# Front pass of a sequence-mixing layer: three matmuls placed side by side in the array, and earlier layer-norm statistics

## The chip, the cores and the metric

The kernel runs on one core of one Trainium2 chip. The metric is the device time of one execution of the whole program, in microseconds (us). A core has TensorE (PE in the rows, its weight loads PEld), VectorE (DVE), ScalarE (ACT), GpSimd (POOL) and SyncE (SP, which here only issues DMAs). The engines run beside each other and are ordered by semaphores alone.

## The reference, cut to what matters

```python
x = hidden                                   # (1, 4096, 1024) float32
h = layernorm(x)                             # per token over 1024 channels
shifted = pad(h, one token)[:, :-1]
xx = shifted - h
xxx = h + xx * time_maa_x
z = tanh(xxx @ time_maa_w1)                  # 1024 -> 160 = 5 mixes x 32
mix = einsum('btfd,fdc->fbtc', z.reshape(.., 5, 32), time_maa_w2)
xw = h + xx * (time_maa_w + mix[0])
dd = tanh(xw @ time_decay_w1) @ time_decay_w2 + time_decay   # 1024 -> 64 -> 1024
w = exp(-exp(dd))                            # decay, used by the recurrence
```

After that come four projections (r, k, v, g) of h mixed with xx in the same way, a recurrence over the 4096 tokens, a group norm, a gate, an output projection, and a second layer norm with the sum of eight factor matrices. The change touches none of these.

## The kernel before, in words

The program is four phases one after the other, with a barrier of all engines between two: front_phase (the code above), streams_phase (the projections), recurrence_phase and ffn_phase. Only front_phase changes.

front_phase works on 8 windows of 512 tokens (w) and in each on 8 blocks of 128 channels (b). Block n = 8w + b is the unit of work, so there are 64. One loop over slots n = 0 to 87 is written out for every engine; in slot n an engine does the steps of several blocks of different age, in a fixed order:

- PE (line 405 on): turn(n), four transposes of the normalised x into `ps_t` (two buffers); mix(n-13), one matmul of 96 rows in the faster fp32r type into `ps_mix` (one buffer); low_rank(n-2), two float32 matmuls that accumulate over the 8 blocks, 128 columns into `ps_za` and 32 columns into `ps_zb`; decay_in(n-15), 64 columns into `ps_d`, accumulating; decay_out(n-24), 64 rows, 128 columns into one of two `ps_out`. All move 512 tokens. A float32 matmul shows as two records in the trace.
- DVE (line 237 on): mix(n-14) = prod and then xf; in the third slot of a window lows (two subtractions for the split of z); shifted(n) = xx and then xxx; and one of statistics (two bn_stats of a tile of 128 tokens), aggregate or scales of the next window.
- ACT (line 329 on): copy_h(n) from `ps_t`; in the second slot of a window finish_z (two tanh, two casts); decay(n-24) = rate and stage, two exponentials; bend, one tanh into `td`, once a window; root (a square root, which needs another activation table) and normalise (four of 128x1024) of the next window.
- SP (line 160 on): the load of x two windows ahead in slot b = 0, the store of each h block, store_z in the slot b = 2 (nine DMAs: for each of three parts the 32 rows of z that mix needs into `zw`, then rows for the later phase into the DRAM scratch `zs`), and the store of each decay block.

The order of x before a window's first turn is therefore: statistics in slots b = 0 to 3 of the window before, aggregate and root in b = 4, scales and the first normalise in b = 5, two in b = 6, the last in b = 7 behind decay on ACT. turn waits for all four normalise steps (`normal`, L410). mix waits until prod has read `ps_mix` (`prod_ready`), and in b = 0 for the three DMAs into `zw`. xx waits for copy_h of the same slot. decay waits for decay_out of the same slot. On PE, the slots 0 to 1 have only turns, mix joins in slot 13, decay_in in 15, decay_out in 24; turn ends in slot 63, low_rank in 65, mix in 76, decay_in in 78, decay_out in 87. The slots from 64 on are called the drain below.

`N_CONSTS` counts the constant loads that copy_h(0), low_rank(0) and the DVE loop wait for.

Of the kernel before, what the change touches and what calls it, by code (L numbers as in the profile page):

```python
# [5 lines left out]
F32 = mybir.dt.float32  # L6
# [6 lines left out]
P = 128  # L13
C = 1024
# [70 lines left out]
def front_phase(nc, x, maa_x, w1, ident_dram, hT, zs, w2_dram, maa_w, dw1_dram, dw2_dram, bias_dram, out):  # L85
# [3 lines left out]

    with ExitStack() as ctx:
        sb = lambda name, shape, dt=F32: ctx.enter_context(nc.sbuf_tensor("n_" + name, shape, dt))
# [12 lines left out]
        w2, w2_full = sb("w2", [3 * DMIX, C], F32R), sb("w2full", [3 * DMIX, C])  # L105
        dw1, dw2 = sb("dw1", [P, CB, DDEC]), sb("dw2", [DDEC, C])
        xb = sb("x", [P, 3, SUB, C])
# [6 lines left out]
        xxx = sb("xxx", [P, 4, WIN])  # L114
        za, zb = sb("za", [P, WIN]), sb("zb", [DMIX, WIN])
        za_hi, zb_hi = sb("zahi", [P, WIN], F32R), sb("zbhi", [DMIX, WIN], F32R)
        za_lo, zb_lo = sb("zalo", [P, WIN], F32R), sb("zblo", [DMIX, WIN], F32R)
        zw = sb("zw", [3 * DMIX, 2, WIN], F32R)
        prod = sb("prod", [P, 2, WIN])
        xf = sb("xf", [P, 4, WIN])  # L120
        td = sb("td", [DDEC, 2, WIN])
        rate = sb("rate", [P, 2, WIN])
        stage = sb("stage", [P, 4, WIN])
        ps_t = [ps(f"pst{n}", [P, WIN]) for n in range(2)]
        ps_za, ps_zb = ps("psza", [P, WIN]), ps("pszb", [DMIX, WIN])
        ps_mix = ps("psmix", [P, WIN])
        ps_d = ps("psd", [DDEC, WIN])
        ps_out = [ps(f"pso{n}", [P, WIN]) for n in range(2)]

        consts, turner, zeroed, zero_stored, w2_ready = sem("consts"), sem("turner"), sem("zeroed"), sem("zero_stored"), sem("w2_ready")  # L130
        x_loaded = [sem(f"x_loaded{n}") for n in range(3)]
        h_stored = [sem(f"h_stored{n}") for n in range(2)]
        z_stored, zw_loaded = sem("z_stored"), [sem(f"zw_loaded{n}") for n in range(2)]
# [9 lines left out]
        block = ctx.enter_context(nc.Block())  # L143
        N_CONSTS = 16 * 9

# [4 lines left out]
        def has(n):  # L150

            return 0 <= n < NB

        def after(eng, semaphore, count):
# [5 lines left out]
        def _(sp):  # L160
            sp.dma_start(ident[:], ident_dram).then_inc(turner, 16)

            def load_x(w):

                after(sp, turned, CB * (w - 2))
                for j in range(SUB):
                    sp.dma_start(xb[:, w % 3, j, :], x[w * WIN + j * P:w * WIN + j * P + P, :]
                                 ).then_inc(x_loaded[w % 3], 16)

# [8 lines left out]
            sp.dma_start(dw1[:], dw1_dram.rearrange("(b p) d -> p b d", p=P)).then_inc(consts, 16)  # L178
            sp.dma_start(dw2[:], dw2_dram).then_inc(consts, 16)
            sp.wait_ge(zeroed, 3)  # L180
# [9 lines left out]
            def store_z(w):  # L190

                cols = slice(w * WIN, w * WIN + WIN)
                sp.wait_ge(z_high, 2 * (w + 1))
                sp.wait_ge(z_low, 2 * (w + 1))

                after(sp, mixed, CB * (w - 1))
                for part, (a, bb) in enumerate(((za_hi, zb_hi), (za_lo, zb_lo), (za_hi, zb_hi))):
                    rows = slice(part * DMIX, part * DMIX + DMIX)
                    sp.dma_start(zw[rows, w % 2, :].bitcast(F32), a[:DMIX, :].bitcast(F32)).then_inc(zw_loaded[w % 2], 16)
                    sp.dma_start(zs[1:4, rows, cols], a[DMIX:, :].bitcast(F32)).then_inc(z_stored, 16)  # L200
                    sp.dma_start(zs[4, rows, cols], bb[:].bitcast(F32)).then_inc(z_stored, 16)

# [34 lines left out]
        def _(dve):  # L237
# [4 lines left out]
            def statistics(w, j):  # L242
                dve.wait_ge(x_loaded[w % 3], 16 * SUB * (w // 3 + 1))
                if j == 0:
                    after(dve, aggr, SUB * w)
                for half in range(2):
                    dve.bn_stats(stats[:, j, 6 * half:6 * half + 6],
                                 xb[:, w % 3, j, 512 * half:512 * half + 512]).then_inc(stat, 1)
# [63 lines left out]
            for n in range(SLOTS):  # L312
                w, b = of(n)
                if has(n - MIX_LAG - 1):
                    mix(n - MIX_LAG - 1)
                if b == Z_LAG and 0 < w <= NW:
                    lows(w - 1)
                if has(n):
                    shifted(n)
                if w + 1 < NW:  # L320
                    if b < SUB:
                        statistics(w + 1, b)
                    elif b == SUB:
                        aggregate(w + 1)
                    elif b == SUB + 1:
                        scales(w + 1)

        @block.scalar
        def _(act):
# [33 lines left out]
            def bend(w):  # L363
                act.wait_ge(d_done, CB * (w + 1))

                after(act, out_done, CB * (w - 1))
                act.activation(td[:, w % 2, :], ps_d[:], ACT.Tanh).then_inc(td_ready, 1)

# [17 lines left out]
            for n in range(SLOTS):  # L386
# [7 lines left out]
                if has(n - D_LAG) and (n - D_LAG) % CB == CB - 1:  # L394
                    bend((n - D_LAG) // CB)
                if w + 1 < NW:
                    if b == SUB:
                        root(w + 1)
                    elif b > SUB:
                        for j in range(SUB):  # L400
                            if b == SUB + 1 + (j + 1) // 2:
                                normalise(w + 1, j)

        @block.tensor
        def _(pe):
# [10 lines left out]
            def low_rank(n):  # L416
                w, b = of(n)
                pe.wait_ge(xxx_ready, n + 1)
                if b == 0:
                    after(pe, z_tanh, 2 * w)  # L420
                if n == 0:
                    pe.wait_ge(consts, N_CONSTS)
                pe.matmul(ps_za[:], w1s[:, b, 0:P], xxx[:, n % 4, :], start=b == 0, stop=b == CB - 1)
                pe.matmul(ps_zb[:], w1s[:, b, P:], xxx[:, n % 4, :], start=b == 0,
                          stop=b == CB - 1).then_inc(z_done, 1)
# [10 lines left out]

            def decay_in(n):
                w, b = of(n)
                pe.wait_ge(xf_ready, n + 1)
                if b == 0:  # L440
                    after(pe, td_ready, w)
                pe.matmul(ps_d[:], dw1[:, b, :], xf[:, n % 4, :], start=b == 0,
                          stop=b == CB - 1).then_inc(d_done, 1)

            def decay_out(n):
                w, b = of(n)
                if b == 0:
                    pe.wait_ge(td_ready, w + 1)
                after(pe, rated, n - 1)
                pe.matmul(ps_out[n % 2][:], dw2[:, b * P:(b + 1) * P], td[:, w % 2, :], start=True,  # L450
                          stop=True).then_inc(out_done, 1)

            for n in range(SLOTS):
# [4 lines left out]
                if has(n - Z_LAG):  # L458
                    low_rank(n - Z_LAG)
                if has(n - D_LAG):  # L460
                    decay_in(n - D_LAG)
                if has(n - RATE_LAG):
                    decay_out(n - RATE_LAG)
# [1402 lines left out]
```

## Time and profile before

| | |
|---|---|
| median of 3 runs | 3401.14 us (3400.11 to 3402.72) |
| the profiled execution | 3399.11 us |
| its span in the profile | 3397.3 us |
| front pass, first instruction to last exponential | about 407 us of the span |
| PE busy, whole span | 3135.3 us (92%) |
| DVE busy, whole span | 1887.1 us (56%) |
| ACT busy, whole span | 1238.6 us (36%) |

Durations of one record include its pipeline; the distance from one start to the next on an engine is the time that a step takes there, and the prediction counts in these distances.

### The profile page before, as it was taken

The numbers are of one execution on the slowest core, as the hardware profiler recorded it, in microseconds if no ns is written. First come the engines' busy times: TensorE is split into PE (matmuls) and PEld (weight loads), VectorE is DVE, ScalarE is ACT, GpSimd is POOL, SyncE is SP. The second block draws the span as 40 slices with busy tenths as digits, with TensorE's granted clock in tenths as the row PEclk, the third lists the DMA queues.
The fourth block names the chain that finished last, engine by engine and source line by source line (L and its number), as shares of the span: only waits on it lengthen the run. The fifth ranks groups of instructions, "written<-read, shape, count | busy, mean of one in ns | idle before, by whom it ended". The sixth has DMA issues, their size and how long they took to land. (4 is left out here: it accounts for less than half of the span.)

```text
span 3397.3 us, 61365 instructions
## 1 busy us (share of the span) xinstructions
PE 3135.3 (92%) x22368; PEld 2382.2 (70%) x22368; DVE 1887.1 (56%) x2578; ACT 1238.6 (36%) x2101; POOL 972.8 (29%) x685
## 2 busy tenths in 40 slices
PE   5999769999999999996999957999999999969999
PEld 2222158888888888884888846877777777758887
DVE  5766155456555654555544347777777777443332
ACT  3555322222222222221222136666666666322221
POOL 1110044434343343432334222323233233012211
PEclk9999579999999999997999967999999999979999
DMA  6544353336333543333333134444444444232221
GB/s 202 166 144 123 111 167 120 122 122 180 123 123 120 165 134 122 125 117 110 122 121 122 62 100 131 132 125 131 123 132 132 130 130 131 75 122 88 88 86 68
DMA packets 332814, 420.00 MB, mean 124 GB/s; under 512 B 32664, under 2 KB 198040, under 8 KB 332600
## 3 DMA queue, kind: packets, MB, share of 16 engines
q1 hardware_dynamic: 332600, 416.87, 39.1%
q8 instruction: 168, 2.75, 0.3%
q14 instruction: 46, 0.38, 0.0%
HBM read 270.51 MB, written 144.71 MB: 122 GB/s over the span
## 5 line engine op out<-in xcount | busy, mean ns | idle before, releaser
L694 POOL TENSOR_TENSOR p_xx<-p_h 128x512 f32<-128x512 f32 x256 | 392.1, 1533 | 1044.4 <-DVE p_prod L746 875.9
L855 PE MATMUL p_out<-p_hi,p_whi 128*128 128x512 f32 x1536 | 604.0, 393 | 5.3 <-DVE p_wlo L733 5.3
L855 PE MATMUL p_out<-p_lo,p_whi 128*128 128x512 f32 x1536 | 604.4, 393 | 0.0
L855 PE MATMUL p_out<-p_hi,p_wlo 128*128 128x512 f32 x1536 | 603.8, 393 | 0.0
L746 DVE SCALAR_TENSOR_TENSOR p_prod<-p_mix,p_maa,p_xx 128x512 f32<-128x512 f32 x256 | 192.1, 750 | 629.9 <-issue 463.4
L807 ACT ACTIVATE p_stage<-p_out 128x512 f32<-128x512 f32 x256 | 153.2, 598 | 776.0 <-PE p_out L855 775.9
L1286 ACT COPY r_rbd<-r_rb 64x512 f32<-64x512 f32 x448 | 282.7, 631 | 327.0 <-DVE r_rb L1147 303.2
L1098 POOL TENSOR_TENSOR r_kb<-r_kb,r_decays 128x512 f32<-128x512 f32 x192 | 226.7, 1181 | 562.5 <-PE r_a L1448 468.2
L738 DVE TENSOR_TENSOR p_lo<-p_xf,p_hi 128x512 fp32r<-128x512 f32 x256 | 365.0, 1434 | 0.2
L855 PEld LDWEIGHTS p_out<-p_hi,p_whi 128*128 128x128 f32 x1536 | 291.3, 190 | 69.3 <-issue 5.8
L855 PEld LDWEIGHTS p_out<-p_hi,p_wlo 128*128 128x128 f32 x1536 | 291.3, 190 | 64.6
L855 PEld LDWEIGHTS p_out<-p_lo,p_whi 128*128 128x128 f32 x1536 | 291.4, 190 | 62.6
L1448 PEld LDWEIGHTS r_a<-r_rbd,r_kb 128*64 128x64 f32 x6144 | 207.7, 145 | 118.6 <-issue 110.8
L1448 PE MATMUL r_a<-r_rbd,r_kb 128*64 128x64 f32 x6144 | 232.2, 232 | 63.5 <-ACT r_rbd L1286 39.0
L799 ACT CAST p_hi<-p_xf 128x512 fp32r<-128x512 f32 x256 | 159.0, 621 | 323.3 <-DVE p_xf L751 323.2
L1161 DVE COPY_PREDICATED r_near<-r_masks,r_a 128x512 f32<-128x512 int32 x192 | 178.1, 928 | 131.8 <-PE r_a L1448 126.8
L1533 PE MATMUL r_w<-r_wohi,r_yhi 128*128 128x512 f32 x512 | 213.9, 418 | 4.8 <-DVE r_xb L1228 4.7
L855 PE MATMUL p_out<-p_whi,p_hi 128*128 128x512 f32 x512 | 202.3, 395 | 12.7 <-DVE p_lo L738 12.6
L1533 PE MATMUL r_w<-r_wohi,r_ylo 128*128 128x512 f32 x512 | 207.2, 405 | 0.0
L1800 PE MATMUL o_f<-o_wfhi,o_hhi 128*128 128x512 f32 x512 | 205.7, 402 | 0.0
L1533 PE MATMUL r_w<-r_wolo,r_yhi 128*128 128x512 f32 x512 | 204.5, 399 | 0.0
L1801 PE MATMUL o_f<-o_wflo,o_hhi 128*128 128x512 f32 x512 | 203.1, 397 | 0.0
(135 smaller groups left out, 5066.9 us busy)
## 6 DMA issues: line engine op xcount, KB each, us to landing
p_h<-hT SPq DMA_DIRECT2D x256, 256.5 KB, 2.9
p_factor<-in_factors SPq DMA_DIRECT2D x128, 256.0 KB, 2.9
n_x<-in_hidden SPq DMA_DIRECT2D x32, 512.0 KB, 6.4
hT<-n_h SPq DMA_DIRECT2D x64, 256.0 KB, 2.9
wT<-n_stage SPq DMA_DIRECT2D x64, 256.0 KB, 2.0
kT<-p_stage SPq DMA_DIRECT2D x64, 256.0 KB, 2.1
rT<-p_stage SPq DMA_DIRECT2D x64, 256.0 KB, 2.1
gT<-p_stage SPq DMA_DIRECT2D x64, 256.0 KB, 2.1
```

The source lines that it names most:

```text
L694: pool.tensor_tensor(xx[:, b % 2, :], h[:, b, 0:WIN], h[:, b, 1:WIN + 1], ALU.subtract).then_inc(xx_ready.sem, 1)
L738: dve.tensor_tensor(lo[:, parity, b, :], xf[:, b % 2, :], hi[:, parity, b, :].bitcast(F32), ALU.subtract).then_inc(lo_ready.sem, 1)
L746: dve.scalar_tensor_tensor(prod[:, b % 2, :], ps_mix[b % 2][:], maas[:, s, b:b + 1], xx[:, b % 2, :], ALU.add, ALU.mult).then_inc(prod_rea ...
L799: act.copy(hi[:, parity, b, :], xf[:, b % 2, :]).then_inc(hi_ready.sem, 1)
L855: mm = pe.matmul(ps_out[n % 4][:], left, right, start=b == 0 and xs is hi and ws is w_hi, stop=b == CB - 1 and xs is lo)
L1098: pool.tensor_tensor(left, left, by(right_decay, left.shape), ALU.mult).then_inc(k_done.sem, 1)
L1161: dve.copy_predicated(dst, msk.to_broadcast(dst.shape), src).then_inc(cp_done.sem, 1)
L1286: placed = act.copy(dst.rearrange("p b (n s) -> p b n s", s=1 << l), right)
L1448: mm = pe.matmul(bank[rows, HALF * b:HALF * b + HALF], kb[:, parity, b, rows], placed[:, b, :, HALF // 2 * q:HALF // 2 * q + HALF // 2], s ...
L1533: mm = pe.matmul(ps_w[:], left[:, own, b, :], right[:, b, cols], start=n == 0, stop=n == 3 * CB - 1)
L1800: pe.matmul(ps_f[g][:], h_hi[:, parity, b, :], wf_hi[:, b, cols], start=b == 0, stop=False)
L1801: pe.matmul(ps_f[g][:], h_hi[:, parity, b, :], wf_lo[:, b, cols], start=False, stop=False)
```

## The change

It does five things, all in front_phase.

1. low_rank is split 96 + 64 instead of 128 + 32 columns. decay_in writes its 64 columns to partitions 64 to 127 of `ps_d`, and is issued straight behind the 64 columns of `ps_zb` (partitions 0 to 63); its waits are taken ahead of the pair.
2. decay_out is done for two blocks at once in every second slot: block n with rows 0 to 63 of `dw2` and `td`, block n + 1 with rows 64 to 127, into the two `ps_out`. It waits until both buffers have been read. `dw2` and `td` hold their 64 rows twice: one more constant load, and bend does two tanh, both from partitions 64 to 127.
3. Statistics of a window begin two slots before the window ahead of it (slots b = 6, 7, 0, 1), aggregate and root follow in b = 2, scales and the normalise steps in b = 3 to 5. The first two windows keep their slots.
4. The first window's statistics wait for their own tile of x instead of all four.
5. store_z issues the three loads of `zw` first, then the six stores to `zs`, which are cut 2 + 2 mixes instead of 3 + 1.

```diff
-        dw1, dw2 = sb("dw1", [P, CB, DDEC]), sb("dw2", [DDEC, C])
+        dw1, dw2 = sb("dw1", [P, CB, DDEC]), sb("dw2", [2 * DDEC, C])
...
-        td = sb("td", [DDEC, 2, WIN])
+        td = sb("td", [2 * DDEC, 2, WIN])
...
-        ps_za, ps_zb = ps("psza", [P, WIN]), ps("pszb", [DMIX, WIN])
+        ps_za, ps_zb = ps("psza", [3 * DMIX, WIN]), ps("pszb", [2 * DMIX, WIN])
...
-        ps_d = ps("psd", [DDEC, WIN])
+        ps_d = ps("psd", [2 * DDEC, WIN])
...
-        N_CONSTS = 16 * 9
+        N_CONSTS = 16 * 10
...
+        def norm_from(w):
+
+            return 0 if w == 1 else (w - 1) * CB - 2
...
-            sp.dma_start(dw2[:], dw2_dram).then_inc(consts, 16)
+            for part in range(2):
+                sp.dma_start(dw2[part * DDEC:(part + 1) * DDEC, :], dw2_dram).then_inc(consts, 16)
...
-                for part, (a, bb) in enumerate(((za_hi, zb_hi), (za_lo, zb_lo), (za_hi, zb_hi))):
-                    rows = slice(part * DMIX, part * DMIX + DMIX)
+                parts = [(slice(part * DMIX, part * DMIX + DMIX), a, bb)
+                         for part, (a, bb) in enumerate(((za_hi, zb_hi), (za_lo, zb_lo), (za_hi, zb_hi)))]
+                for rows, a, bb in parts:
                     sp.dma_start(zw[rows, w % 2, :].bitcast(F32), a[:DMIX, :].bitcast(F32)).then_inc(zw_loaded[w % 2], 16)
-                    sp.dma_start(zs[1:4, rows, cols], a[DMIX:, :].bitcast(F32)).then_inc(z_stored, 16)
-                    sp.dma_start(zs[4, rows, cols], bb[:].bitcast(F32)).then_inc(z_stored, 16)
+                for rows, a, bb in parts:
+                    sp.dma_start(zs[1:3, rows, cols], a[DMIX:, :].bitcast(F32)).then_inc(z_stored, 16)
+                    sp.dma_start(zs[3:5, rows, cols], bb[:].bitcast(F32)).then_inc(z_stored, 16)
...
-                dve.wait_ge(x_loaded[w % 3], 16 * SUB * (w // 3 + 1))
+                if w:
+                    dve.wait_ge(x_loaded[w % 3], 16 * SUB * (w // 3 + (1 if w % 3 else 0)))
+                else:
+                    dve.wait_ge(x_first[j], 16)
...
-                if w + 1 < NW:
-                    if b < SUB:
-                        statistics(w + 1, b)
-                    elif b == SUB:
-                        aggregate(w + 1)
-                    elif b == SUB + 1:
-                        scales(w + 1)
+                for t in range(1, NW):
+                    since = n - norm_from(t)
+                    if 0 <= since < SUB:
+                        statistics(t, since)
+                    elif since == SUB:
+                        aggregate(t)
+                    elif since == SUB + 1:
+                        scales(t)
...
-                act.activation(td[:, w % 2, :], ps_d[:], ACT.Tanh).then_inc(td_ready, 1)
+                for part in range(2):
+                    act.activation(td[part * DDEC:(part + 1) * DDEC, w % 2, :], ps_d[DDEC:, :], ACT.Tanh
+                                   ).then_inc(td_ready, 1)
...
-                if w + 1 < NW:
-                    if b == SUB:
-                        root(w + 1)
-                    elif b > SUB:
-                        for j in range(SUB):
-                            if b == SUB + 1 + (j + 1) // 2:
-                                normalise(w + 1, j)
+                for t in range(1, NW):
+                    since = n - norm_from(t)
+                    if since == SUB:
+                        root(t)
+                    for j in range(SUB):
+                        if since == SUB + 1 + (j + 1) // 2:
+                            normalise(t, j)
...
-                pe.matmul(ps_za[:], w1s[:, b, 0:P], xxx[:, n % 4, :], start=b == 0, stop=b == CB - 1)
-                pe.matmul(ps_zb[:], w1s[:, b, P:], xxx[:, n % 4, :], start=b == 0,
+                pe.matmul(ps_za[:], w1s[:, b, 0:3 * DMIX], xxx[:, n % 4, :], start=b == 0, stop=b == CB - 1)
+
+            def low_rank_rest(n):
+                w, b = of(n)
+                pe.matmul(ps_zb[:], w1s[:, b, 3 * DMIX:], xxx[:, n % 4, :], start=b == 0,
                           stop=b == CB - 1).then_inc(z_done, 1)
...
-                pe.matmul(ps_d[:], dw1[:, b, :], xf[:, n % 4, :], start=b == 0,
+                pe.matmul(ps_d[DDEC:, :], dw1[:, b, :], xf[:, n % 4, :], start=b == 0,
                           stop=b == CB - 1).then_inc(d_done, 1)
...
-                    pe.wait_ge(td_ready, w + 1)
-                after(pe, rated, n - 1)
-                pe.matmul(ps_out[n % 2][:], dw2[:, b * P:(b + 1) * P], td[:, w % 2, :], start=True,
-                          stop=True).then_inc(out_done, 1)
+                    pe.wait_ge(td_ready, 2 * (w + 1))
+                after(pe, rated, n)
+                for half in range(2):
+                    rows = slice(half * DDEC, half * DDEC + DDEC)
+                    pe.matmul(ps_out[half][:], dw2[rows, (b + half) * P:(b + half + 1) * P], td[rows, w % 2, :],
+                              start=True, stop=True).then_inc(out_done, 1)
...
                 if has(n - D_LAG):
+                    wait_decay_in(n - D_LAG)
+                if has(n - Z_LAG):
+                    low_rank_rest(n - Z_LAG)
+                if has(n - D_LAG):
                     decay_in(n - D_LAG)
-                if has(n - RATE_LAG):
+                if has(n - RATE_LAG) and (n - RATE_LAG) % 2 == 0:
                     decay_out(n - RATE_LAG)
```

## Rows read from the trace of the kernel before

**Rows 1.** Windows: busy time and instructions by engine, PE clock, DMA, per stretch

```profile
112.53:284.28 171.75, 157.64 (x417) 48.65 (x417) 116.53 (x195) 97.41 (x144) 24.12 (x32) 0.98 0.49 158
284.28:321.97 37.69, 37.69 (x104) 12.02 (x105) 23.20 (x35) 15.65 (x27) 0.00 (x0) 1.00 0.42 135
343.34:406.94 63.60, 60.64 (x66) 15.72 (x66) 11.55 (x16) 25.85 (x40) 0.00 (x0) 0.50 0.22 81
```

**Rows 2.** Timeline of PE, one slot (start, us, line, operation, idle before)

```profile
132.70 0.66 PE L413 MATMUL n_pst<-n_ident,n_x 128*128 128x128 f32 x4
133.11 0.48 PE L434 MATMUL n_psmix<-n_zw,n_w 96*128 96x512 f32 x1
133.44 1.02 PE L423 MATMUL n_psza<-n_xxx,n_w 128*128 128x512 f32 x2
134.39 1.04 PE L424 MATMUL n_pszb<-n_xxx,n_w 128*32 128x512 f32 x2
135.36 1.07 PE L442 MATMUL n_psd<-n_xf,n_dw 128*64 128x512 f32 x2
136.37 1.12 PE L450 MATMUL n_pso<-n_td,n_dw 64*128 64x512 f32 x2
```

**Rows 3.** Timeline of DVE, a slot with lows and statistics

```profile
122.43 0.74 DVE L293 SCALAR_TENSOR_TENSOR n_prod<-n_psmix,n_maaw,n_xx 128x512 f32<-128x512 f32 x1
123.20 0.69 DVE L298 TENSOR_TENSOR n_xf<-n_prod,n_h 128x512 f32<-128x512 f32 x1
123.81 0.68 DVE L286 TENSOR_TENSOR n_zalo<-n_za,n_zahi 128x512 fp32r<-128x512 f32 x1
124.41 0.67 DVE L286 TENSOR_TENSOR n_zblo<-n_zb,n_zbhi 32x512 fp32r<-32x512 f32 x1
125.02 0.67 DVE L272 TENSOR_TENSOR n_xx<-n_h 128x512 f32<-128x512 f32 x1
125.72 0.75 DVE L277 SCALAR_TENSOR_TENSOR n_xxx<-n_xx,n_maa,n_h 128x512 f32<-128x512 f32 x1
126.39 1.28 DVE L247 BATCH_NORM_STATS2 n_stats<-n_x 128x6 f32<-128x512 f32 x2
127.59 0.73 DVE L293 SCALAR_TENSOR_TENSOR n_prod<-n_psmix,n_maaw,n_xx 128x512 f32<-128x512 f32 x1
```

**Rows 4.** Timeline of ACT, from finish_z to the next copy_h

```profile
206.20 0.60 ACT L355 ACTIVATE n_za<-n_psza 128x512 f32<-128x512 f32 x1 [0.84 <-PE n_pszb L424]
...
208.26 0.69 ACT L374 ACTIVATE n_rate<-n_pso,n_bias 128x512 f32<-128x512 f32 x1
...
209.51 0.57 ACT L349 COPY n_h<-n_pst 128x512 f32<-128x512 f32 x1
```

**Rows 5.** Timeline of ACT, root and normalise

```profile
138.89 1.28 ACT L335 ACT_TABLE_LOAD   x1
...
149.64 2.36 ACT L339 ACTIVATE n_x<-n_x,n_nmr,n_rstd 128x1024 f32<-128x1024 f32 x2
```

**Rows 6.** Timeline of PE, the first turn of a window

```profile
155.15 0.66 PE L413 MATMUL n_pst<-n_ident,n_x 128*128 128x128 f32 x4 [2.57 <-ACT n_x L339]
```

**Rows 7.** Windows of L1453 alone in the recurrence: PE and PEld busy, clock, DMA

```profile
2624.88:2625.00 0.12, 0.11 (x2) 0.11 (x4) 1.00 1.01 410
2624.88:2625.98 1.10, 1.09 (x16) 0.85 (x16) 1.00 0.78 317
```

**Rows 8.** Timeline of PE, first waits for z in `zw`, and the drain behind the last

```profile
68.02 0.76 PE L434 MATMUL n_psmix<-n_zw,n_w 96*128 96x512 f32 x1 [5.39 <-DMA n_zw<-n_zahi]
...
343.34 0.79 PE L434 MATMUL n_psmix<-n_zw,n_w 96*128 96x512 f32 x1 [5.20 <-DMA n_zw<-n_zahi]
344.06 1.97 PE L442 MATMUL n_psd<-n_xf,n_dw 128*64 128x512 f32 x2
345.96 2.07 PE L450 MATMUL n_pso<-n_td,n_dw 64*128 64x512 f32 x2
```

**Rows 9.** Timeline of ACT, the first copy_h

```profile
26.53 1.07 ACT L349 COPY n_h<-n_pst 128x512 f32<-128x512 f32 x2 [4.73 <-DMA n_dw<-in_time_decay_w]
```

More of the change, by code:

```diff
@@ L114, in front_phase @@
         xxx = sb("xxx", [P, 4, WIN])
-        za, zb = sb("za", [P, WIN]), sb("zb", [DMIX, WIN])
-        za_hi, zb_hi = sb("zahi", [P, WIN], F32R), sb("zbhi", [DMIX, WIN], F32R)
-        za_lo, zb_lo = sb("zalo", [P, WIN], F32R), sb("zblo", [DMIX, WIN], F32R)
+        za, zb = sb("za", [3 * DMIX, WIN]), sb("zb", [2 * DMIX, WIN])
+        za_hi, zb_hi = sb("zahi", [3 * DMIX, WIN], F32R), sb("zbhi", [2 * DMIX, WIN], F32R)
+        za_lo, zb_lo = sb("zalo", [3 * DMIX, WIN], F32R), sb("zblo", [2 * DMIX, WIN], F32R)
         zw = sb("zw", [3 * DMIX, 2, WIN], F32R)
@@ L131, in front_phase @@
         x_loaded = [sem(f"x_loaded{n}") for n in range(3)]
+        x_first = [sem(f"x_first{j}") for j in range(SUB)]
         h_stored = [sem(f"h_stored{n}") for n in range(2)]
@@ L167, in load_x @@
                     sp.dma_start(xb[:, w % 3, j, :], x[w * WIN + j * P:w * WIN + j * P + P, :]
-                                 ).then_inc(x_loaded[w % 3], 16)
+                                 ).then_inc(x_loaded[w % 3] if w else x_first[j], 16)
             load_x(0)
@@ L435, in mix, with wait_decay_in @@
                           stop=True).then_inc(mixed, 1)
-            def decay_in(n):
+            def wait_decay_in(n):
                 w, b = of(n)
@@ L440, in decay_in @@
                 if b == 0:
-                    after(pe, td_ready, w)
-                pe.matmul(ps_d[:], dw1[:, b, :], xf[:, n % 4, :], start=b == 0,
+                    after(pe, td_ready, 2 * w)
+            def decay_in(n):
+                w, b = of(n)
+                pe.matmul(ps_d[DDEC:, :], dw1[:, b, :], xf[:, n % 4, :], start=b == 0,
                           stop=b == CB - 1).then_inc(d_done, 1)
```

## The prediction, written before the changed kernel ran

> **What bounds the kernel now.** The change is confined to the front pass, about 407 of 3397 us, so I read that stretch alone, first by windows. From 112.53 to 284.28 run four token windows in 171.75 us, 42.9 each, with PE busy 157.6; the window from 284.28 on, which prepares no successor, takes 37.69 with PE busy for all of it [rows 1]. So PE sets the pace: 37.69 / 8 = 4.71 us a slot. The four windows before lose 4 x 5.2 = 21 us beside that. One such place is the first turn of a window, where PE has been idle 2.57 us for the last normalise on ACT [rows 6].
>
> The timeline of PE splits a slot by distances from start to start: turn 0.41, mix 0.33, za 0.95, zb 0.97, decay_in 1.01, and the rest of 4.71 is decay_out, 1.04 [rows 2]. The narrow matmuls cost as much as the full one.
>
> From 343.34 on the drain takes 63.60 us at a clock of 0.50, which is 1.2 GHz, after an idle stretch of 5.20 in which PE waited for z in `zw` [rows 1, 8]. There the steps are mix 0.72, decay_in 1.90, decay_out 2.0 (its 2.07 less the 0.07 by which decay_in's 1.97 exceeds its distance), 4.62 a slot [rows 8].
>
> **Part by part: PE.** If tiles beside each other really run together, zb and decay_in cost 1.01 instead of 1.98, and two decay_out cost 1.04 instead of 2.08. The nearest evidence is L1453 in the recurrence, 64-column float32 matmuls in turn on partitions 0 and 64: two matmul records and four weight loads in the first 0.12 us, all sixteen records in 1.10 us [rows 7]. Transposes of the same 128 moving columns start about 0.10 apart (four make the 0.41 of a turn [rows 2]), so sixteen in a row would need 1.6. I take full overlap; the other bound is none. A slot is then 0.41 + 0.33 + 0.95 + 1.01 = 2.70 where it is odd and 3.74 with the decay_out pair: 3.22 on average, against 4.71.
>
> The Trainium skill ("TensorE: Matmul & The Clock Gate", Part 3: Packing small matmuls) states that matmuls start and end strictly in program order. A float32 matmul has two records, so for a lone pair that would allow only the second of the first beside the first of the second: 1.5 steps, an odd slot of 3.2 and an even one of 4.7. The trace disagrees as far as it goes: two records are running before any second one could [rows 7]. No row has a lone pair of 512 columns.
>
> **DVE and ACT.** They keep their work, so they must now be asked. DVE in start distances: prod 0.77, xf 0.61, xx 0.70, xxx 0.67, two bn_stats 1.20, lows 1.21 [rows 3]. A window is 8 x 2.75 + 4 x 1.20 + 1.21 = 28.0, 3.5 a slot, above PE's 3.22. ACT: finish_z 2.06, decay 1.25 [rows 4], root 1.3 for its table and an estimated 0.2, then 1.3 again for the exponential's table, a normalise about 1.15 [rows 5], a copy 0.55. That is 8 x 1.8 + 2.06 + 2.8 + 4.6 + 2 x 0.5 for the now doubled bend = 24.9. No engine fills a window, but they hand over to each other in a fixed order, so I walk through one.
>
> The handovers: copy starts 0.69 behind a turn if ACT is free; in odd slots it comes behind a rate that had to wait for the pair, so 1.36. xx follows 0.6 behind copy (its 0.57 [rows 4] and a little). Mix on PE follows 0.79 behind prod (0.74 long [rows 3]). mix to the next turn is 2.29, with the pair 3.33. decay in even slots starts 0.1 behind the pair. Aggregate and scales get 0.3 each, an estimate.
>
> Zero is the turn of b = 2 in a middle window; a prod is left over from statistics and starts at 1.6, so mix at 2.4 and **b = 3 turns at 5.7**. On ACT finish_z ends 2.2, decay 3.4, copy 3.4, decay behind the pair 7.1, root 8.6, and only then copy(3). DVE has lows until 4.2, xx, xxx, prod(3) 5.9: mix 6.7, **b = 4 at 9.0**. xx(3) comes 9.2, scales end 10.85 = prod(4), mix 11.6, **b = 5 at 15.0**. ACT meanwhile loads the table, decays, normalises once, copy(4) 12.8; xx(4) 13.4, prod(5) 14.8, mix 15.6, **b = 6 at 17.9**. decay(4) behind the pair, two normalises, copy(5) 18.6, prod(6) 20.6, mix 21.4, **b = 7 at 24.7**. Then statistics: mix(7) 25.5, **b = 0 at 27.8**; DVE is full, prod(0) 30.2, mix 31.0, **b = 1 at 34.3**; mix 35.0, **b = 2 at 37.3**, with prod again 1.6 behind. So a window is 37.3, not 42.9: PE's 12 us of cut work are mostly given back, since DVE and ACT end its waits. Without statistics the same walk gives 3.73 a slot.
>
> The earlier statistics remove the wait of rows 6: the last normalise ends 6 us ahead of the first turn. Its price is 2.4 us of DVE in slots b = 6 and 7, which stand in the walk.
>
> **The sum.** Main stretch, slots 24 to 63: before 171.75 + 37.69 = 209.4. After: three windows of 37.3, a fourth of 36.9 (its last two slots have no statistics), a fifth of 30.9 (the walk without statistics), 179.7. The walk leaves PE idle about 3 us at b = 6 and at b = 0. The wait of 2.57 in [rows 6] is as long as these, and 5.20 did end in the lower clock [rows 1, 8]. The four windows of [rows 1] average 0.98, so some already fall. I add 6 us, bounds 0 and 15: 184 to 186. Main stretch **-25**.
>
> Ramp, before slot 24: the second dw2 load stands ahead of copy(0), which waits for dw2 [rows 9]. The first window's earlier statistics are hidden by that same wait, 4.73 us: worth nothing. dw2 costs +1 (bounds 0 and 3: 256 KB, at the 158 GB/s of [rows 1] 1.7). The wait of 5.39 for z [rows 8] shortens, since the third `zw` load no longer stands behind four stores; I take 3, near the middle of 0 and 5.39. Slots 14 to 23 had no decay_out; PE drops to 2.7 there but DVE holds them at 4.0 where statistics are (2.75 + 1.20), as long as before. With decay_in hidden in the others I get 4 us more. Ramp **-6**.
>
> Drain: slots 64 to 68 stay near 8.5 + 10, with the wait for z 3 shorter. Then at 1.2 GHz eight slots of 0.72 + 1.90 + 2.00 / 2 = 3.62 give 29.0, the wait for bend 1.6 (two tanh now), two slots without mix 5.8, bend again 1.3. The last four pairs lose the alternation of buffers: 2.0 of PE, then 0.1 and 2.0 until ACT has read both, 16.3 in all. That is 54.0 against 63.6 [rows 1]: **-9.6**, with z **-12.6**.
>
> In all -25 - 6 - 12.6 = -44 on the profiled execution's 3399.1, 3355. The median of the runs shown is 2 us above it: **3357**.
>
> **Rivals.**
> - *The drain wakes up.* Its low clock persisted with PE 95% busy on 64 rows or 64 columns [rows 1, 8]; now a third of its time is a pair that fills the array. At 2.4 GHz a drain slot is 0.33 + 1.01 + 0.52 = 1.86. Eight save 14, the rest 7, less some 4 before it wakes: -17, 3340. For: mix and pairs fill more. Against: decay_in stands alone there.
> - *The walk is too smooth.* More waits at the joints, a window of 40 instead of 37.3: +14, 3371. For: DVE, ACT and PE are all within a quarter of each other. Against: every handover is from a row.
> - *The tiles don't overlap, or half.* With none, PE keeps 4.71 and only the boundary waits, `zw` and a little more go: some -15, 3386. With half (a slot of 3.9), about -25, 3376. Against: [rows 7].
> - *The clock, on the slow side.* PE waits more often, drops to 1.2 GHz in the main stretch and stays. An odd slot is then 0.8 + 0.7 + 1.9 + 1.9 = 5.3, an even one 7.3 (each step about twice [rows 2, 8]): 6.2 on average against 4.6 in the walk. The 40 slots would take 250, so +16 in all after ramp and drain are counted: 3417. It outweighs the gain of 44 from about 28 slots of the 40 on. Against: in these slots PE would be busy without a break, and with full-width matmuls the clock did hold 1.00 [rows 1]. The Trainium skill ("TensorE: Matmul & The Clock Gate", HAM oscillation) warns of just such idle gaps between bursts.
>
> **How the numbers follow.** Forecast with the drain at 1.2 GHz 0.55, own range 3346 to 3366; drain awake 0.17; walk too smooth 0.15; no or half overlap 0.08; clock 0.05. The range 3335 to 3381 takes in the first three, the half overlap and the bounds of dw2, `zw` and the lost clock. This kernel's runs tell a difference of 0.2%, 6.8 us, from none. Every case but the clock is over 6.8 below; where overlap and walk fail together it could be within. Faster 0.91, same 0.03, slower 0.06.
>
> **What would show it.** In the PE timeline zb and decay_in start some nanoseconds apart, and the next step 1.0 behind both; likewise the decay_out pair. Windows of about 37 us, PE busy about 26 to 29 of them, its waits now by prod; DVE's waits for copy much shorter. No wait of a turn for normalise behind the first window. Mean clock in the main stretch at 0.9 or above. A drain of about 54 us at 0.50 from its first mix. Streams, recurrence and the last phase unchanged. Wrong, if two tiles start half a matmul apart, if windows stay above 41, or if the clock of the main stretch is nearer 0.5.

## The result, and the profile after

The changed kernel takes 3383.94 us (median of 5, 3378.72 to 3388.12) against 3400.21 beside it: a ratio of 0.9949 with a 95% interval of 0.9934 to 0.9963. It is faster by 16 us, half a per cent, which is above the 6.8 us that count as a difference here. The forecast was 44 faster, and the time lies 3 us above the range of 3335 to 3381. Its own runs spread over 9.4 us, those of before over 2.8.

The profiled execution took 3388.12 us, the slowest of the five, with a span of 3386.3. The front pass ends at 395.0 instead of 406.9; streams, recurrence and the last phase take the same time within 1.2 us each. The profiled execution is 4 us slower than the median, so its stretches are a little longer than the usual ones. Cut where the prediction cuts it, counted in the two profiled executions:

| stretch | before, us | forecast | after, us | change | forecast change |
|---|---|---|---|---|---|
| start to slot 24 | 112.5 | 106.5 | 106.5 | -6.0 | -6 |
| slots 24 to 55 | 171.8 | about 153 | 176.7 | +4.9 | |
| slots 56 to 63 | 37.7 | 30.9 | 38.3 | +0.6 | |
| both (slots 24 to 63) | 209.4 | 184 to 186 | 215.0 | +5.6 | -25 |
| slots 64 to 68 | 21.4 | 18.4 | 15.8 | -5.6 | -3 |
| drain from the last wait for z on | 63.6 | 54.0 | 57.7 | -5.9 | -9.6 |

The windows view of the changed kernel, for the stretches of [rows 1] (columns as there):

```profile
106.50:283.20 176.70, 134.37 (x419) 43.11 (x417) 112.33 (x189) 98.94 (x147) 21.86 (x32) 0.84 0.43 152
283.20:321.50 38.30, 27.94 (x105) 9.62 (x104) 24.56 (x37) 18.28 (x31) 0.18 (x1) 0.92 0.40 142
337.30:394.80 57.50, 30.13 (x66) 7.54 (x64) 11.40 (x16) 27.66 (x44) 0.00 (x0) 0.70 0.29 106
```

Look at the clock column. In the first row it is 0.84 where it was 0.98 [rows 1]. A mean of 0.84 between the levels 1.00 and 0.50 says that PE spent about a third of the stretch at 1.2 GHz. PE's 134 us are not 134 us of work at full speed.

The timeline of PE, an odd slot at full clock, b = 1:

```profile
156.93 0.66 PE L429 MATMUL n_pst<-n_ident,n_x 128*128 128x128 f32 x4
157.34 0.48 PE L453 MATMUL n_psmix<-n_zw,n_w 96*128 96x512 f32 x1
157.66 1.02 PE L439 MATMUL n_psza<-n_xxx,n_w 128*96 128x512 f32 x2
158.61 0.64 PE L443 MATMUL n_pszb<-n_xxx,n_w 128*64 128x512 f32 x1
158.62 0.64 PE L464 MATMUL n_psd<-n_xf,n_dw 128*64 128x512 f32 x1
159.09 0.59 PE L443 MATMUL n_pszb<-n_xxx,n_w 128*64 128x512 f32 x1
159.10 0.59 PE L464 MATMUL n_psd<-n_xf,n_dw 128*64 128x512 f32 x1
159.62 0.66 PE L429 MATMUL n_pst<-n_ident,n_x 128*128 128x128 f32 x4
```

The tiles do run side by side: the two start 0.01 apart, their second records too, and the next step follows 1.01 behind (159.62 - 158.61). The odd slot takes 2.69 (159.62 - 156.93) for a forecast of 2.70. The Trainium skill's rule of strict program order ("TensorE: Matmul & The Clock Gate", Part 3), read as an order of records, would have put the first record of the second tile at 159.09; it does not hold for the two records of float32 matmuls on different tiles.

And an even slot of the same window, b = 6:

```profile
179.33 0.66 PE L429 MATMUL n_pst<-n_ident,n_x 128*128 128x128 f32 x4
183.05 0.80 PE L453 MATMUL n_psmix<-n_zw,n_w 96*128 96x512 f32 x1 [3.06 <-DVE n_prod L306]
183.64 1.91 PE L439 MATMUL n_psza<-n_xxx,n_w 128*96 128x512 f32 x2
...
187.39 2.08 PE L474 MATMUL n_pso<-n_td,n_dw 64*128 64x512 f32 x4
189.40 0.66 PE L429 MATMUL n_pst<-n_ident,n_x 128*128 128x128 f32 x4
```

PE is idle 3.06 us for prod, as the walk had it (3.1). Then every step takes about twice its time, until 189.40: the slot's work behind the wait is 6.35 us instead of 3.33. In the walk b = 7 turns at 24.7; here it turns at 29.8 (189.40 less the 159.62 of b = 2). The other even slots of the four windows have idle stretches too: 1.8 to 2.0 us in b = 2, 2.2 to 2.7 in b = 4, 2.2 in b = 0 (1.0 in the first). The walk had them as well (2.0, 2.2 and 2.8). The clock fell in 13 of the 16 even slots, so the stretches of 2 us count beside those of 3.

The second loss is in the drain, in the timeline of ACT:

```profile
341.32 0.69 ACT L390 ACTIVATE n_rate<-n_pso,n_bias 128x512 f32<-128x512 f32 x1 [1.33 <-PE n_pso L474]
355.00 0.63 ACT L395 ACTIVATE n_stage<-n_rate 128x512 f32<-128x512 f32 x1 [12.99 <-DMA wT<-n_stage]
```

ACT waits 12.99 us for a `stage` buffer whose store to `wT` has not landed. On SP's queue that store stands behind the nine DMAs of store_z: the buffer was full at 334.8, SP issued its store at 343.7, and it landed at 354.9, 11.2 us after its issue, where the median of these stores from 300 us on is 2.0. The waits of ACT between 300 and 360 us:

```profile
ACT n_stage L395 <- DMA wT<-n_stage: 18.7, 2, 13.0
```

There were no such waits before. The other one, 5.7 us, is in slots 56 to 63. With it gone (e2) they take 5.6 less of the 7.4 us by which they are above forecast.

### The profile page after: what moved, and what is told of

It is laid out like the page before. It is cut to its first block and busy times, and to the rows that moved or that the text cites. A ratio compares the mean times of both kernels' runs of the same rounds, so it can differ in the third digit from the quotient of the medians.

```text
span 3386.3 us, 61374 instructions
## 1 busy us (share of the span) xinstructions
PE 3063.4 (90%) x22368; PEld 2364.8 (70%) x22368; DVE 1886.4 (56%) x2578; ACT 1242.0 (37%) x2109; POOL 971.7 (29%) x685
```

## The experiments

Each ratio is to the kernel before, run beside it (3401.8, 3400.0 and 3399.3 us in three groups of runs). The edits are to the changed kernel, 3383.94, except in e12. That kernel was not run again beside them; a difference to it is one of medians from different groups, and the medians of before differ by 2.5 us between groups. Stretches are read from the one profiled execution of each run.

### e1: dummy matmuls that keep PE busy

```diff
+            def fillers(n):
+                if 14 <= n < NB:
+                    for _ in range(6 if n % CB in (4, 6, 0) else 2):
+                        pe.matmul(ps_d[:DDEC, :], w2[:, :DDEC], w2[:, :WIN], start=True, stop=True)
...
                     turn(n)
+                fillers(n)
```

> The changed kernel with dummy matmuls (96 rows, 64 columns, 512 moving, the faster type, into the unused half of the ps_d bank) on PE behind the turn of slots 14 to 63: six in slots b = 4, 6 and 0, two elsewhere. They do no useful work and can only add PE time. Theory A (the main stretch lost its gain because PE, idle about 3 us in some slots, fell to 1.2 GHz, and a cold slot of 5 to 7 us is then the bound): mean clock of the main stretch 0.95 or more instead of 0.83, windows of 37 to 39 us instead of 43 to 46, about 3360 in all. Rival B (the windows are long because of the handovers themselves): clock up, windows still 43 or more, 3385 or slower. Rival C (64 columns don't hold the clock): clock near 0.83, about 3390.

Measured 3337.13, ratio 0.9814 (0.9798 to 0.9831). The windows row of the four windows, to be laid beside the 176.70 above:

```profile
106.20:261.50 155.30, 133.60 (x530) 52.88 (x528) 112.85 (x190) 98.97 (x147) 20.36 (x32) 1.00 0.50 173
```

PE does more, and the stretch is 21 us shorter, at a clock of 1.00: windows of 37.8 to 39.9 where the walk said 37.3. Theory A holds, B and C fall. The total is 23 us below the expected 3360, though: only 20 of the 47 us are in the front pass (it ends at 375.3 instead of 395.0); 28 are in the recurrence, whose code was not touched. That is taken up at e5.

### e2: eight stage buffers

```diff
-        stage = sb("stage", [P, 4, WIN])
+        stage = sb("stage", [P, 8, WIN])
...
-                after(act, stored[n % 4], 16 * (n // 4))
+                after(act, stored[n % 8], 16 * (n // 8))
```

> The changed kernel with eight stage buffers for the decay instead of four. Theory: the waits of the second exponential for the store (18.7 us in the profile of the changed kernel, one of 5.7 and one of 13.0) go, the 13 us in the drain altogether, so about 10 to 15 us faster than the changed kernel, 3368 to 3374. Rival: behind the wait stands z in zw or the clock, and less than 5 us is gained, 3380.

Measured 3361.20 (3356.84 to 3363.70), ratio 0.9888 (0.9871 to 0.9904): 23 us faster than the changed kernel, more than expected. The waits for the store fall from 18.7 to 1.2 us. Slots 56 to 63 take 32.7 instead of 38.3 and the drain 42.9 instead of 57.7, 20 of the 31 us by which the front pass of the profiled execution is shorter. The other 12 are in the four windows:

```profile
106.90:271.50 164.60, 123.25 (x418) 40.69 (x416) 112.33 (x189) 98.92 (x147) 21.35 (x32) 0.91 0.46 163
```

In these windows no store was waited for in either kernel, and PE's idle stretches are of the same lengths. The difference is how often the clock fell: in 8 of the 16 even slots instead of 13. How much of that is chance between executions and how much belongs to the buffers isn't settled. It gives a direct price for a fall, though. Here is a slot b = 6 of e2, to be laid beside the one above (179.33 to 189.40):

```profile
175.34 0.66 PE L429 MATMUL n_pst<-n_ident,n_x 128*128 128x128 f32 x4
179.06 0.50 PE L453 MATMUL n_psmix<-n_zw,n_w 96*128 96x512 f32 x1 [3.06 <-DVE n_prod L306]
179.40 1.02 PE L439 MATMUL n_psza<-n_xxx,n_w 128*96 128x512 f32 x2
...
181.36 1.13 PE L474 MATMUL n_pso<-n_td,n_dw 64*128 64x512 f32 x4
```

The same block waits the same 3.06 us, the clock stays at full speed, and the slot takes 7.1 us (the next turn is at 182.42) instead of 10.1.

### e3: no tiles side by side

```diff
-                pe.matmul(ps_d[DDEC:, :], dw1[:, b, :], xf[:, n % 4, :], start=b == 0,
+                pe.matmul(ps_d[:DDEC, :], dw1[:, b, :], xf[:, n % 4, :], start=b == 0,
...
-                for half in range(2):
-                    rows = slice(half * DDEC, half * DDEC + DDEC)
...
+                pe.matmul(ps_out[n % 2][:], dw2[:DDEC, b * P:(b + 1) * P], td[:DDEC, w % 2, :], start=True,
+                          stop=True).then_inc(out_done, 1)
...
-                if has(n - RATE_LAG) and (n - RATE_LAG) % 2 == 0:
+                if has(n - RATE_LAG):
```

> The changed kernel without tiles beside each other: decay_in on the same columns as the low-rank rest and behind it, decay_out one block a slot. Earlier statistics, zw first and the doubled constants and tanh stay. Theory A (tiles save PE work, the clock takes it back): PE is busy again, the clock is 0.97 or more, slots 4.7, windows 38 to 39 because the wait for normalise is gone, and the drain 63 us as before: 3380 to 3386, no slower than the changed kernel. Rival B (the tiles bring the gain measured): 3395 or more.

Measured 3391.09, ratio 0.9967 (0.9958 to 0.9977), between the two expectations. The clock is back at 0.99, and the four windows are 11 us *shorter* than with tiles:

```profile
109.90:275.60 165.70, 153.48 (x418) 51.28 (x417) 112.77 (x190) 98.33 (x146) 23.87 (x32) 0.99 0.46 162
```

PE's longest wait in these windows is 1.2 us. Tiles bring 7 us in all. In the profiled executions they bring 13 in the drain (70.7 us without; both have a wait for the decay's store there, 10.3 us in e3) and 3 before slot 24, and cost 11 in the main stretch.

### e4: statistics in their old slots

```diff
-            return 0 if w == 1 else (w - 1) * CB - 2
+            return (w - 1) * CB
```

> The changed kernel with statistics, root and normalise back in the slots of before. Theory A: PE waits at the first turn of a window, as before, 3 to 6 us, the clock falls there too, windows 44 to 47, 3388 to 3396. Rival: the earlier statistics cost as much DVE time in b = 6 and 7 as they save, and this is as fast as the changed kernel or faster, 3380.

Measured 3380.74 (3378.12 to 3384.45), ratio 0.9946: as fast as the changed kernel. My theory is wrong here and the rival right. The wait of [rows 6] is back, 4.2 us at the first turn of four windows, but PE waits less for prod (27.4 us instead of 38.0 in the four windows) and the clock falls less (0.89). So the part of the change that removes that wait is worth nothing in this kernel; whether it is with the clock held was not run.

### e5: 88 tiny matmuls at the start of PE

```diff
             pe.wait_ge(turner, 16)
+            for _ in range(88):
+                pe.matmul(ps_d[:DDEC, :DDEC], ident[:, :DDEC], ident[:, :DDEC], start=True, stop=True)
```

> The changed kernel with 88 tiny matmuls (64 columns, 64 moving) at the very start of PE, where it waits for x until 18 us. They do nothing useful and cost no time there. The run with fillers was 28 us faster in the recurrence, whose code is the same, and there every second loop turn was 27.7 instead of 30.3 us; its profile has 70 packets in the instruction queue, not 168. Theory: the recurrence's loop is fetched again each turn or not by where PE's code lies, so a shift of PE's code alone can bring the recurrence to 975 us from 1003, 3356 in all. Rival: it is something that the fillers did to the clock or the data, and padding leaves 1003, 3384.

Measured 3424.58, ratio 1.0077. The front pass ends at 385.8, but the recurrence, counted here and below with the barrier behind it, takes 36 us longer: 1039.0 instead of 1003.3. The expected direction was the other one, as in e1. The rival, that padding changes nothing, falls: code put ahead of it on PE changes the time of a loop that was not edited. The instruction queue on the page of the changed kernel,

```profile
q8 instruction: 168, 2.75, 0.3%
```

and on that of e1:

```profile
q8 instruction: 70, 1.15, 0.1%
```

and the waits of PE in the recurrence of the changed kernel, 2200 to 2700 us, for "issue", that is for nothing that the profile shows:

```profile
PE r_a L1441 <- issue: 13.9, 9, 1.7
PE r_a L1476 <- issue: 5.6, 9, 0.9
```

In e1 the same view over 500 us lists nothing, and every pair of chunks takes 55.4 us instead of about 58. Over the whole recurrence these waits of PE for "issue" go with its time: 12 us in e1, 29 in e11 and e12, 36 in the changed kernel, 57 in e5, for a recurrence of 975, 992, 1003 and 1039. The counts of the instruction queue do so only in part: they set e1 and e8 (70) apart from all others, but 168, 169 (e5) and 171 (e11, e12) don't tell 1003, 1039 and 992 apart. That PE's loop is fetched again in every turn, and in e1 is not, fits both, but no run took fetching away by itself: the cause is not shown.

### e6: the DMAs of store_z in their old order

```diff
-                for rows, a, bb in parts:
                     sp.dma_start(zs[1:3, rows, cols], a[DMIX:, :].bitcast(F32)).then_inc(z_stored, 16)
```

> The changed kernel with the nine DMAs of store_z in the order of before (one zw, then its two zs, three times; the cut 2 + 2 stays). Theory: PE then waits again for z in zw, some 3 us longer in the ramp and 3 us longer in the drain, and the wait of the second exponential for the store behind them is the same or shorter: 3384 to 3390. Rival: the stores to zs delay the decay's store alike in both orders and the order is worth nothing, 3380 to 3384.

Measured 3391.01 (3383.99 to 3398.58), ratio 0.9974 (0.9961 to 0.9987): by the medians 7 us slower, just above what counts as a difference, with runs 14.6 apart. The direction of the theory held, its size did not: PE waited for z in seven windows, not two:

```profile
PE n_psmix L452 <- DMA n_zw<-n_zahi: 37.8, 7, 11.2
```

That the shorter slots no longer hide it is likely, not shown. No wait for the decay's store was listed in this run. So the 7 us are a balance: up to slot 24 this execution is 18.3 us longer than that of the changed kernel, and its drain is 42.6 us instead of 57.7. Issuing `zw` first made the front of the pass shorter and, with four buffers, brought the 13 us wait into the drain.

### e8: dummies and eight buffers

> The run with fillers plus eight stage buffers. Theory: both losses add up, the clock's and the store's: front pass ends at 355 to 358 us instead of 375, about 3320 if the recurrence stays at 975. Rival: with the fillers the store is no longer waited for, 3335.

Measured 3314.35, ratio 0.9749 (0.9733 to 0.9766). The edits are those of e1 and e2 together, and both losses add up. With the 28 us of the recurrence put back it is 3342.7; e1 likewise 3365.4. So the dummies give 18.5, the buffers 22.7, both 41.2 on the changed kernel. The windows rows, main stretch and drain:

```profile
104.40:255.50 151.10, 133.62 (x530) 52.98 (x528) 112.87 (x190) 98.93 (x147) 20.39 (x32) 1.00 0.51 177
255.50:290.80 35.30, 32.80 (x134) 13.47 (x132) 24.70 (x37) 18.33 (x32) 0.23 (x1) 1.00 0.43 154
304.60:348.70 44.10, 27.73 (x66) 7.23 (x64) 11.40 (x16) 27.78 (x44) 0.00 (x0) 0.79 0.38 140
```

151.1 for the four windows, where the walk gave 148.8 before anything was added for the clock. The 4.2 us by which they are shorter than e1's aren't a matter of the clock, which is 1.00 in both: e1 has one wait of ACT for the decay's store in every window, 4.3 us together, and e8 has none.

### e7, e9, e10: looser handovers in place of dummies

All three have eight stage buffers. e9 doubles `ps_mix`, and makes room for it by letting z's second group and the decay's first factor share one tile of PSUM:

```diff
-        ps_za, ps_zb = ps("psza", [3 * DMIX, WIN]), ps("pszb", [2 * DMIX, WIN])
-        ps_mix = ps("psmix", [P, WIN])
-        ps_d = ps("psd", [2 * DDEC, WIN])
+        ps_za, ps_zd = ps("psza", [3 * DMIX, WIN]), ps("pszd", [P, WIN])
+        ps_mix = [ps(f"psmix{n}", [P, WIN]) for n in range(2)]
...
-                after(pe, prod_ready, n)
-                pe.matmul(ps_mix[:], w2[:, b * P:(b + 1) * P], zw[:, w % 2, :], start=True,
+                after(pe, prod_ready, n - 1)
+                pe.matmul(ps_mix[n % 2][:], w2[:, b * P:(b + 1) * P], zw[:, w % 2, :], start=True,
```

e10 puts ACT's decay one slot behind PE's pair, and its store with it; e7 has both edits:

```diff
-        SLOTS = NB + RATE_LAG
+        SLOTS = NB + RATE_LAG + 1
...
-                if has(n - RATE_LAG):
-                    store_decay(n - RATE_LAG)
+                if has(n - RATE_LAG - 1):
+                    store_decay(n - RATE_LAG - 1)
...
-                if has(n - RATE_LAG):
-                    decay(n - RATE_LAG)
+                if has(n - RATE_LAG - 1):
+                    decay(n - RATE_LAG - 1)
```

> The changed kernel with the handovers loosened and no fillers: eight stage buffers; ps_mix doubled, for which ps_zb and ps_d share one bank (partitions 0 to 63 and 64 to 127), so mix waits for the prod before the last; and ACT's decay one slot later than the matmul pair, so copy_h does not stand behind it. Theory (the idle stretches that let the clock fall come from these handovers): clock of the main stretch 0.95 or more, windows 33 to 38, 3335 to 3350 with a recurrence of 1003. Rival (DVE is the bound and PE falls into the lower clock all the same): clock below 0.9, windows 40 or more, 3360 as with eight stage buffers alone.

> The changed kernel with eight stage buffers and the doubled ps_mix, decay on ACT in its old slot. Theory (the wait of mix for prod is the idle time that lets the clock fall, and the longest of the handovers): clock 0.95 or more, windows 35 to 37, 3325 to 3335 with a recurrence of 1003. Rival (copy_h behind decay on ACT is the longer one): clock about 0.9, windows 39 or more, 3350 to 3360.

> The changed kernel with eight stage buffers and ACT's decay one slot later, ps_mix single. Theory as before: copy_h comes sooner but mix still waits for prod, so PE idles as long; windows 36 to 41, 3335 to 3355. Rival (decay ahead of copy_h is the whole loss): windows 31 to 33 as in the run with both, 3305 to 3315.

| run | edit | us | ratio (95%) | front pass ends | four windows, clock |
|---|---|---|---|---|---|
| e7 | both | 3305.38 | 0.9721 (0.9705 to 0.9737) | 317.0 | 128.9, 0.93 |
| e9 | ps_mix doubled | 3307.18 | 0.9730 (0.9716 to 0.9745) | 314.7 | 128.2, 0.97 |
| e10 | decay a slot later | 3311.49 | 0.9740 (0.9725 to 0.9755) | 318.6 | 127.8, 1.00 |

Each alone does what both do, which I had not expected: 50 to 56 us under e2, and 72 to 79 under the changed kernel. The windows row of e10:

```profile
104.10:231.90 127.80, 111.31 (x418) 38.44 (x416) 113.39 (x190) 97.29 (x146) 20.54 (x32) 1.00 0.58 201
```

32 us a window, DVE busy for 89% of it: it is now the engine with the least room, though that it sets the pace was not tested. The wait of mix for prod in the main stretch, of the changed kernel:

```profile
PE n_psmix L453 <- DVE n_prod L306: 38.0, 17, 3.1
```

and of e10, with a single `ps_mix`:

```profile
PE n_psmix L453 <- DVE n_prod L306: 14.8, 20, 1.1
```

The longest went from 3.1 to 1.1 us, and the clock no longer fell. In e8, the dummies with eight buffers, the same row reads:

```profile
PE n_psmix L453 <- DVE n_prod L306: 15.0, 16, 1.2
```

At nearly the same waits and the same clock of 1.00, e10's windows are still 5.8 us shorter than e8's (32.0 for 37.8). So the clock is not the whole gain of e10. The rest is the shorter handover, or in part the time that the dummies take on PE; the two were not told apart. The time that the rival of e10 gave was right, but its reason, that decay ahead of copy_h is the whole loss, is too strong: e9 leaves decay where it was, and cutting the same loop at its other end serves as well. In e7 the clock fell once in each of the last three windows (0.95), and they took 31.2 us each, less than e10's at 1.00. There a fall cost nothing that can be seen.

### e11 and e12: PE's code moved

e11 is e7 with 176 tiny matmuls at the start of PE:

```diff
+            for _ in range(176):
+                pe.matmul(ps_zd[:DDEC, :DDEC], ident[:, :DDEC], ident[:, :DDEC], start=True, stop=True)
```

and e12 is the kernel before with as many, the lines on its own `ps_d`:

```diff
+            for _ in range(176):
+                pe.matmul(ps_d[:, :DDEC], ident[:, :DDEC], ident[:, :DDEC], start=True, stop=True)
```

> The loosened kernel with 176 tiny matmuls at the start of PE, where it waits for x. They should cost nothing there. Theory: PE's code then lies as in the run with fillers, the recurrence takes 975 us and the whole 3277. Rival: 88 of them made the recurrence 36 us longer, and 176 do the same or more: 3340 or above. If placement were no cause at all: 3305.

> The kernel before with the same 176 tiny matmuls at the start of PE. If the recurrence depends on where PE's code lies, it takes another time than 1002 us here too: 975 us (3372 in all) if what counts is the shift, which differs from the loosened kernel's only by the few instructions of PE that the change removed; 1002 (3400) if placement is no cause.

e11 took 3295.11, ratio 0.9693 (0.9680 to 0.9707), the fastest version; e12 took 3389.72, ratio 0.9973 (0.9964 to 0.9982). The recurrence took 991.6 and 991.7 us: neither 975 nor 1003, and the same in both, although one front pass is 94 us shorter than the other. So the recurrence's time goes with what stands ahead of it in PE's code, and not with how long the front pass takes. The theory of e11, that 176 matmuls give the 975 of e1, is wrong: the number of them does not settle it. It also says that e12, the kernel before with useless work at its start, is 10 us faster than the kernel before.

## Why the prediction was wrong

- **Tiles side by side** (1.01 for the pair, 2.70 and 3.74 a slot): right, 1.01 and 2.69 measured, and 3.36 from mix to the next turn in an even slot for a forecast of 3.33. The rival without overlap is out.
- **The walk** (37.3 a window): right as long as the clock holds. With dummies the windows took 37.3 to 37.9 (e8), and where the clock held, a slot b = 6 took 7.1 us (e2) for the walk's 6.8. Its idle stretches of 3.1, 2.2 and 2.0 us came as 3.06, 2.2 to 2.7 and 1.8 to 2.0. Only DVE's waits for copy did not become shorter (75.1 us from slot 24 on for 69.7).
- **"I add 6 us, bounds 0 and 15" for the clock**: this is the step that failed. I took the few falls of the kernel before as the measure (its trace has one idle stretch of 2.57 us a window, and the clock fell behind two of the four), though my walk had two idle stretches of about 3 us and two of 2 in every window. The measured mean clock is 0.84, the windows 42.7 to 45.7, beyond the 41 that the prediction itself had named as a sign of being wrong. The four windows took 25.6 us more than with the dummies in the profiled executions (176.7 against the 151.1 of e8); in the medians the dummies are worth 18.5.
- **The slow rival** had the mechanism, but as all or nothing: the clock falls and comes back within a slot, again and again. Its price was in between, so no case covered it. Its own sum has a slip besides: 250 us for the 40 slots against 209.4, less 6 and 12.6 for ramp and drain, is +22 on the kernel before, 3423, and not +16.
- **The store of the decay** was in no sum, and this is the second step that failed. I costed the moved DMAs of store_z by what PE waits for, and did not ask what stands behind them on SP's queue, and that four buffers cover 19 us at 4.71 a slot but under 8 at 1.9. It cost 18.7 us of ACT's time in the profile; e2 gives 22.7 back.
- **Drain**: at 1.2 GHz throughout, I said. It ran its first slots at full clock, stopped for the store, went on at 0.50, and came back to full clock for another 13.6 us, with PE busy for 10.9 of them. The last 17.7 were at 0.50 again:

```profile
337.30:346.40 9.10, 4.42 (x13) 1.24 (x11) 4.28 (x6) 3.21 (x5) 0.00 (x0) 1.00 0.13 45
357.00:363.50 6.50, 6.49 (x9) 1.35 (x9) 1.44 (x2) 1.20 (x2) 0.00 (x0) 0.50 0.14 50
363.50:377.10 13.60, 10.91 (x30) 2.88 (x28) 5.68 (x8) 10.00 (x16) 0.00 (x0) 1.00 0.33 124
```

  The rival of an awake drain was half right: its mean is 0.70 (0.79 in e8). With eight buffers it is 42.9 (e2) for a forecast of 54.0. That it took 57.7, near the forecast, is luck: a faster drain and a wait that no sum had.
- **Earlier statistics**: the wait of [rows 6] went as forecast, but e4 shows no gain in time. **zw first**: forecast 3 + 3 us, e6 gives 7, but as the balance of two larger terms. **Ramp**: forecast -6, measured -6.0; this agreement is of the sum, and partly luck: without zw first the ramp was 18 us longer (e6), where the forecast gave 3 to that part.

The two losses together are 41.2 us, more than the 27 by which the forecast was missed. With both removed the kernel takes 3342.7, which is 14 below the forecast of 3357: in e8 the drain is 44.1 for 54.0 and slots 64 to 68 are 13.8 for 18.4. So two terms were too small and one too large, and the miss shows only their difference.

## What to carry to other kernels

When one engine's work is cut below that of its neighbours, its idle time takes a shape, and for TensorE the shape counts. In this kernel the clock stayed at 1.00 where the longest idle stretch of PE in the four windows was 1.1 or 1.2 us (e8, e10), and fell once with as long a one in e3. With a stretch of 1.8 to 3.1 us in nearly every even slot it fell in 8 (e2) and 13 slots of 16, and a fall cost up to another 3 us in the slot. The length of one stretch does not tell whether it falls: behind 3.06 us it fell four times of four in the changed kernel and once of four in e2. Walk one period, look for the longest waits, and break them (a second buffer, or a consumer one step later) before counting the gain. And ask for each ring of buffers how many microseconds it covers at the new pace, with everything that stands ahead of its store on the queue.

## What the hardware showed that I had not expected

- The time of an unchanged loop depended on the matmuls that stand ahead of it in the engine's code: the recurrence took 1002 to 1006 us in seven of the twelve runs and in both kernels, 975 with the dummies (e1, e8), 992 with 176 tiny matmuls ahead, 1039 with 88. A difference between two kernels should be checked for this before it is explained: here the lengths of the other phases in the changed kernel were the same within 1.2 us, so its verdict doesn't hang on it. By what rule the placement counts stays open.
- Where PE came back from an idle stretch of 3.06 us it ran at 1.2 GHz for 6.3 us; in the same window it came back from 1.99 us (162.27) at full clock, but behind 2.21 us (152.06) it was at 1.2 GHz, and behind 2.19 us (171.68) the clock fell when PE had already resumed.
- Useless matmuls made the kernel faster by 18.5 us beyond what placement explains.
